# Experts of a routed feed-forward layer: padding rows left out of the gathers and scatter-adds, gathered rows turned in the rounded format, gather issued first

## The chip, the core and the metric

The kernel runs on one core of a Trainium2 chip. Five engines with their own instruction queues share one SBUF: TensorE (PE in the profile, its weight loads PEld), VectorE (DVE), ScalarE (ACT), GpSimd (POOL) and the queue that issues plain transfers (SP). Semaphores are the only order between them. The metric is device microseconds of one execution, from three runs; one more execution was recorded by the hardware profiler, and all rows below come from it.

## What is computed

The reference is one gated layer: cross-attention, and then a feed-forward part with a shared expert and 32 routed ones. The change touches the routed experts only:

```python
idx, w = _route(xf, Wr, br)                      # 2048 tokens, 6 experts of 32 each
gate = jnp.zeros((T, E), w.dtype).at[jnp.arange(T)[:, None], idx].add(w)

def step(acc, ew):                               # over the 32 experts
    w1, w2, g = ew                               # 256 x 512, 512 x 256, one gate per token
    h = jnp.square(jax.nn.relu(xf @ w1.T)) @ w2.T
    return (acc + g[:, None] * h, None)
```

A token's gate is zero for all experts but six, so 2048 x 6 = 12,288 rows of tokens have to go through an expert.

## The kernel before

The stages follow each other, each in a block that all engines leave together: `project` (queries, keys, values), `attend` (beside it, the experts' weights are turned into `wt_scr`), `mix` (output projection, normalisation, shared expert, gates; it writes the normalised rows with their 32 gates, 544 values each, into `xn_scr`), `route`, `experts` and `finish`.

**route** (line 1267) gives each expert whole blocks of 128 rows, 128 blocks in all, or 16,384 rows for 12,288 that are needed. Its last steps turn the plan into a table of 128 rows x 128 blocks on VectorE (lines 1478 to 1482). `row_token` is the row of `xn_scr` to be gathered, where a padding row, which belongs to no token, is given row 0. `row_sum` is the row of `sums_scr` to be added to, where a padding row gets one of 128 dump rows behind the 2048 real ones (`nobody`, line 1480). GpSimd waits for `row_token` and issues the first three gathers (line 1337).

**experts** (line 1488) runs through 128 blocks in steps; the engines work on different blocks of a step, tied by semaphores. In step s:

- PE multiplies block s with the first weights (`e_h`, lines 1625 to 1627). Full precision is made of two rounded parts, hi and lo, and three products: lo x hi, hi x hi, hi x lo. There are 4 x 3 products of 256 columns. Then it turns the hidden rows of block s-1 (`turn_h`, line 1647, two 128 x 128 pieces), turns the gathered rows of block s+2 (`turn_x`, line 1619, four pieces), and multiplies block s-2 with the second weights (`e_y`, 2 x 3 products of 512 columns). A turn is a transpose on PE: the piece is loaded as weights, and the 128 x 128 identity is streamed against it, here both in plain fp32.
- ACT makes relu (line 1564) and square, and the hi parts of what was turned; it also makes the hi part of a quarter of a later expert's weights.
- DVE makes the lo parts (`hT_lo` line 1594, `xT_lo` line 1588), multiplies `e_y` by the gate (line 1601, into one of four buffers `y`; it waits on `added` until the scatter-add that used the buffer has landed), and makes the lo part of a quarter of the weights (line 1264). PE waits for whole weights on `w_low` at each fourth block (line 1634).
- SP loads those weights from `wt_scr` in quarters of 256 KB, one for each block (line 1245).
- POOL issues, for each block b, the scatter-add of `y` (line 1543: 128 rows of 2,048 bytes) and then the gather for block b+8 into one of eight buffers `xg` (line 1547: 128 rows of 2,176 bytes). The scatter-add waits for `y_kept` and for the one two blocks earlier to have landed, since each token's sum lies in one of two copies of `sums_scr` by the parity of the block:

```python
pool.wait_ge(y_kept, b + 1)
wait(pool, added[b % 2], 16 * (b // 2))
pool.indirect_dma_start(out=sums_scr[b % 2], ... row_sum[:, b:b + 1] ..., compute_op=ALU.add).then_inc(added[b % 2], 16)
n = b + GATHERS
if n < BLOCKS:
    pool.indirect_dma_start(out=xg[b % GATHERS][:], ... row_token[:, n:n + 1] ...).then_inc(x_in[b % GATHERS], 16)
```

**finish** (line 1666) loads the two copies, adds them and stores the result, once the last scatter-add has landed. Other names of the change: `constants` (line 1716) makes the identity `ident` on POOL ahead of everything.

Of the kernel before, what the change touches and what calls it, by code (L numbers as in the profile page):

```python
# [1266 lines left out]
def route(nc, sem, chosen, xn_scr, wt_scr, w_raw, w_in, w_hi, w_lo, w_high, w_low, xg, x_in, row_token, row_sum, block_plan, block_expert, expert_at, ident):  # L1267
# [6 lines left out]
    with ExitStack() as es:  # L1274
# [24 lines left out]
        nobody, sum_f, token_f = (sb(n, [P, BLOCKS]) for n in ("nobody", "sum_f", "token_f"))  # L1299
# [12 lines left out]
        own_done, own_spread, order_done = (sem(f"r_{n}") for n in ("own_done", "own_spread", "order_done"))  # L1312

        with nc.Block() as block:
# [7 lines left out]
            @block.gpsimd  # L1322
            def _(pool):
                pool.memset(ones[:], 1.0)
                pool.memset(before_mask[:], 1.0).then_inc(consts, 1)
                pool.iota(tile_i[:], pattern=[[P, NT]], base=0, channel_multiplier=0)
                pool.iota(block_i[:], pattern=[[0, 1]], base=0, channel_multiplier=1)
                pool.iota(token_i[:], pattern=[[P, NT]], base=1, channel_multiplier=1)
                pool.iota(number_i[:], pattern=[[1, P]], base=0, channel_multiplier=0)
                pool.iota(dump_i[:], pattern=[[0, 1]], base=NT * P + 1, channel_multiplier=1).then_inc(consts, 1)  # L1330
                pool.wait_ge(consts, 1)

                pool.affine_select(out=before_mask[:], in_=before_mask[:], compare_op=ALU.is_ge, fill=0.0, base=-1,
                                   pattern=[[1, P]], channel_multiplier=-1).then_inc(consts, 1)
# [36 lines left out]
            def _(dve):  # L1371
# [116 lines left out]
def experts(nc, sem, wt_scr, w_raw, w_in, w_hi, w_lo, w_high, w_low, xn_scr, xg, x_in, sums_scr, row_token, row_sum, block_plan, block_expert, expert_at, ident):  # L1488
# [3 lines left out]
    with ExitStack() as es:  # L1492
# [34 lines left out]
        with nc.Block() as block:  # L1527
# [5 lines left out]
            @block.gpsimd  # L1533
            def _(pool):

                for n in range(FIRST, GATHERS):
                    pool.indirect_dma_start(out=xg[n][:], out_offset=None, in_=xn_scr,
                                            in_offset=bass.IndirectOffsetOnAxis(ap=row_token[:, n:n + 1], axis=0),
                                            compute_op=ALU.bypass).then_inc(x_in[n], 16)
# [45 lines left out]
            def _(dve):  # L1585
# [4 lines left out]
                def body(s, r, u):  # L1590
                    i = r % 2
                    if has(s, 1):
                        dve.wait_ge(h_high, s)
                        dve.tensor_tensor(hT_lo[1 - i][:], turn_h[:, 0:HID], f32(hT_hi[1 - i][:]), ALU.subtract).then_inc(h_low, 1)  # L1594
                    if has(s, -2):
                        low_x(s + 2, i)
                    if has(s, 2):
                        dve.wait_ge(y_done, s - 1)
                        wait(dve, added[i], 16 * (DEEP // 2 * u + (r - 2) // 2 + 1 - DEEP // 2))
                        expert = dve.value_load(block_expert[0:1, s - 2:s - 1], min_val=0, max_val=EXPERTS - 1)  # L1600
                        dve.tensor_scalar(y[(s - 2) % DEEP][:], y_ps[i][:], xg[(s - 2) % GATHERS][:, bass.ds(expert + DIM, 1)], None,  # L1601
                                          ALU.mult).then_inc(y_kept, 1)
# [113 lines left out]
def constants(nc, sem, ident):  # L1716
    steps = sem("c_steps")
    with nc.Block() as block:
        @block.gpsimd
        def _(pool):  # L1720
            pool.memset(ident[:], 0.0).then_inc(steps, 1)
            pool.wait_ge(steps, 1)
            pool.affine_select(out=ident[:], in_=ident[:], compare_op=ALU.not_equal, fill=1.0, base=0,
                               pattern=[[-1, P]], channel_multiplier=1).then_inc(steps, 1)
            pool.wait_ge(steps, 2)


def program(nc, x, ctx_1024, fside_BxSx2_0, g_xattn, g_ffn, L0_xattn_Wq, L0_xattn_Wkv, L0_xattn_Wout, L0_xattn_bout,
            L0_ffn_Wr, L0_ffn_br, L0_ffn_W1, L0_ffn_W2, L0_ffn_Ws1, L0_ffn_Ws2, out):
    with ExitStack() as es:  # L1730
# [10 lines left out]
        constants(nc, sem, ident)  # L1741
# [22 lines left out]
        row_token, row_sum = (es.enter_context(nc.sbuf_tensor(n, [P, BLOCKS], mybir.dt.int32)) for n in ("row_token", "row_sum"))  # L1764
# [4 lines left out]
        xg = [es.enter_context(nc.sbuf_tensor(f"xg{i}", [P, ROW], F32)) for i in range(GATHERS)]  # L1769
# [4 lines left out]
        route(nc, sem, chosen, xn_rows, wt_scr, w_raw, w_in, w_hi, w_lo, w_high, w_low, xg, x_in, row_token, row_sum, block_plan, block_expert, expert_at, ident)  # L1774
        experts(nc, sem, wt_scr, w_raw, w_in, w_hi, w_lo, w_high, w_low, xn_rows, xg, x_in, sums_scr, row_token, row_sum, block_plan, block_expert, expert_at, ident)
# [24 lines left out]
```

## Time and profile before

| | |
|---|---|
| three runs: median (lowest to highest) | 1461.55 us (1459.91 to 1464.97) |
| the profiled execution: its time, its span | 1462.28 us, 1460.6 us |
| expert stage, first turn on PE to its last product | 944 to 1411 us |
| busy share over the span: PE, PEld, DVE, ACT, POOL | 87%, 62%, 66%, 49%, 37% |
| DMA queue of POOL (all stages): packets, MB, share of the 16 engines | 32,672, 82.33, 27.0% |
| relu of `e_h`, line 1564: count, idle of ACT ahead of it, put down to PE | 128, 194.0 us |

The span is the time from the first to the last instruction. A busy share is an average over stages with different limits, so a stage is read by itself: what each engine was busy there, and which wait ends last. Matmuls are pipelined; the durations of neighbours overlap, and what one costs is the distance between starts. The profile puts a wait down to the semaphore that came last; "issue" is time in which it shows none.

### The profile page before, as it was taken

What the parts mean: (1) busy time and instruction counts of PE and PEld (TensorE: products, weight loads), DVE (VectorE), ACT (ScalarE), POOL (GpSimd) and SP (SyncE); (2) the same over time, 40 slices, a digit from 0 to 9 for tenths busy, and PEclk for the clock granted to TensorE, in tenths of its full rate; (3) what the DMA queues carried; (4) which work ended last, traced back from release to release, by engine and by line L of the source; (5) the groups of instructions that cost most, each with busy time, mean ns of one, the idle gap of its engine ahead of it and who ended that gap; (6) DMA issues with size and microseconds to landing.
All of it is one profiled execution on the core that took longest, in us unless ns stands there. A gap on an engine that the chain in (4) does not pass through costs nothing. (4 is left out here: it accounts for less than half of the span.)

```text
span 1460.6 us, 27153 instructions
## 1 busy us (share of the span) xinstructions
PE 1277.6 (87%) x7520; PEld 901.1 (62%) x7521; DVE 963.0 (66%) x1870; ACT 713.5 (49%) x1280; POOL 538.8 (37%) x460
## 2 busy tenths in 40 slices
PE   4998799999999999957999843599999999999960
PEld 4787344444444444425777633498888888988850
DVE  6875567777777777717665459866666666667633
ACT  3333177777777777742222201065555555555520
POOL 2333122212221212121121210257677777777740
PEclk9999589999999999978999966899999999999985
DMA  6778678878998999544333111199999999999969
GB/s 201 195 204 221 189 207 216 206 206 240 208 217 225 224 222 207 159 150 145 119 107 114 52 50 58 53 238 217 222 228 215 223 224 225 224 217 224 163 95 345
DMA packets 190989, 272.11 MB, mean 186 GB/s; under 512 B 39584, under 2 KB 107168, under 8 KB 186816
## 3 DMA queue, kind: packets, MB, share of 16 engines
q1 hardware_dynamic: 155936, 184.70, 45.6%
q0 software_dynamic: 32672, 82.33, 27.0%
q10 hardware_dynamic: 2304, 4.20, 0.7%
q8 instruction: 30, 0.49, 0.2%
q14 instruction: 47, 0.39, 0.1%
HBM read 160.79 MB, written 109.84 MB: 185 GB/s over the span
## 5 line engine op out<-in xcount | busy, mean ns | idle before, releaser
L673 DVE TENSOR_REDUCE a_tops<-a_top_ps 128x1 f32<-128x512 f32 x512 | 329.7, 686 | 127.8 <-PE a_top_ps L734 127.8
L627 ACT ACTIVATE a_probs<-a_logit_ps 128x1024 f32<-128x1024 f32 x256 | 257.6, 1024 | 70.0 <-PE a_logit_ps L744 68.7
L1543 POOL DMA_INDIRECT sums_scr<-e_y,row_sum x128 | 202.3, 1580 | 89.9 <-DMA sums_scr<-e_y,row_sum 39.6
L734 PE MATMUL a_top_ps<-k_op,q_op 48*128 48x512 f32 x512 | 187.2, 519 | 3.5 <-DVE a_tops L673 3.4
L597 POOL TENSOR_TENSOR a_less_hi<-a_minus,a_one 4x512 fp32r<-4x512 f32 x32 | 33.0, 1030 | 358.8 <-ACT a_minus L633 358.8
L1625 PE MATMUL e_h_ps<-w_hi,e_xT_lo 128*128 x512 | 150.1, 293 | 2.3 <-issue 1.0
L734 PEld LDWEIGHTS a_top_ps<-k_op,q_op 48*128 48x128 f32 x512 | 79.2, 190 | 117.8 <-DVE a_tops L673 79.4
L1547 POOL DMA_INDIRECT xg<-xn_scr,row_token x120 | 136.7, 1139 | 36.6 <-issue 29.9
L1627 PE MATMUL e_h_ps<-w_lo,e_xT_hi 128*128 x512 | 145.8, 285 | 0.0
L1626 PE MATMUL e_h_ps<-w_hi,e_xT_hi 128*128 x512 | 145.6, 284 | 0.0
L1564 ACT ACTIVATE e_relu<-e_h_ps 128x256 f32<-128x256 f32 x128 | 49.3, 385 | 194.0 <-PE e_h_ps L1627 194.0
L1601 DVE TENSOR_SCALAR e_y<-e_y_ps,xg 128x512 f32<-128x512 f32 x128 | 96.1, 751 | 70.7 <-DMA sums_scr<-e_y,row_sum 52.3
L757 PE MATMUL a_av_ps<-a_probs,a_v_ones 128*32 128x512 f32 x1024 | 137.2, 608 | 1.3 <-ACT a_probs L627 0.8
L1625 PE MATMUL e_y_ps<-w_hi,e_hT_lo 128*128 x256 | 111.7, 436 | 2.9 <-issue 2.6
L1625 PEld LDWEIGHTS e_h_ps<-w_hi,e_xT_lo 128*128 128x128 f32 x512 | 98.0, 192 | 23.4 <-issue 18.9
L1258 ACT CAST w_hi<-w_raw 128x512 fp32r<-128x512 f32 x128 | 80.6, 630 | 62.7 <-DMA w_raw<-wt_scr 62.5
L644 ACT COPY a_w_turned<-a_turn_ps 128x512 f32<-128x512 f32 x128 | 74.0, 578 | 63.3 <-PE a_turn_ps L725 50.3
L1594 DVE TENSOR_TENSOR e_hT_lo<-e_turn_h,e_hT_hi 128x256 fp32r<-128x256 f32 x128 | 54.4, 425 | 74.4 <-ACT e_hT_hi L1571 74.0
L1627 PE MATMUL e_y_ps<-w_lo,e_hT_hi 128*128 x256 | 100.9, 394 | 0.0
L1626 PE MATMUL e_y_ps<-w_hi,e_hT_hi 128*128 x256 | 100.1, 391 | 0.0
L1626 PEld LDWEIGHTS e_h_ps<-w_hi,e_xT_hi 128*128 128x128 f32 x512 | 98.4, 192 | 2.3
L1627 PEld LDWEIGHTS e_h_ps<-w_lo,e_xT_hi 128*128 128x128 f32 x512 | 98.4, 192 | 0.0
(304 smaller groups left out, 2544.2 us busy)
## 6 DMA issues: line engine op xcount, KB each, us to landing
wt_scr<-a_w_turned SPq DMA_DIRECT2D x32, 1024.0 KB, 4.2
w_raw<-wt_scr SPq DMA_DIRECT2D x128, 256.0 KB, 5.2
w_raw<-in_L_ffn_W SPq DMA_DIRECT2D x32, 512.0 KB, 4.7
a_w_raw<-in_L_ffn_W SPq DMA_DIRECT2D x32, 512.0 KB, 4.9
q_op<-qT_scr SPq DMA_DIRECT2D x192, 64.0 KB, 4.4
k_op<-kT_scr SPq DMA_DIRECT2D x192, 64.0 KB, 4.6
sums_scr<-m_zeros POOLq DMA_DIRECT2D x18, 256.0 KB, 2.3
p_x<-in_x SPq DMA_DIRECT2D x4, 1024.0 KB, 11.1
```

The lines of the kernel that those rows point to most:

```text
L627: act.activation(probs[s % 2][:, 2 * slot:2 * slot + 2, :].rearrange("p j q -> p (j q)"), logit_ps[slot][:], ACT.Exp, scale=1.0 / math.sqr ...
L644: act.copy(w_turned[j // 4][:, j % 4 * 512:(j % 4 + 1) * 512], turn_ps[:]).then_inc(unit_kept, 1)
L673: dve.reduce_max(tops[i][:, head, c:c + 1], top_ps[odd][:], AX.X).then_inc(top_found, 1)
L734: pe.matmul(top_ps[odd][:], q_op[i][rows, pair, c * P:(c + 1) * P], k_op[i][rows, pair, :], start=True, stop=True).then_inc(top_scored, 1)
L757: last = pe.matmul(av_ps[32 * j:32 * (j + 1), :], v_ones[i][:, c, QUAD * quad + j, :], probs[s % 2][:, j, :], start=(c == 0), stop=(c == T ...
L1258: act.copy(w_hi[chunk_of(u, c)], w_raw[u % W_RAW][:, chunk_of(0, c)[2]]).then_inc(w_high, 1)
L1543: pool.indirect_dma_start(out=sums_scr[b % 2], out_offset=bass.IndirectOffsetOnAxis(ap=row_sum[:, b:b + 1], axis=0), in_=y[b % DEEP][:], i ...
L1547: pool.indirect_dma_start(out=xg[b % GATHERS][:], out_offset=None, in_=xn_scr, in_offset=bass.IndirectOffsetOnAxis(ap=row_token[:, n:n + 1 ...
L1601: dve.tensor_scalar(y[(s - 2) % DEEP][:], y_ps[i][:], xg[(s - 2) % GATHERS][:, bass.ds(expert + DIM, 1)], None, ALU.mult).then_inc(y_kept, 1)
L1625: pe.matmul(out, lo, w_high_part, start=first, stop=False)
L1626: pe.matmul(out, hi, w_high_part, start=False, stop=False)
L1627: return pe.matmul(out, hi, w_low_part, start=False, stop=last)
```

## The change

Four things are done together.

1. The gathers and scatter-adds get a bound of 2047 on their row numbers, and a row beyond it is left out of the transfer instead of being an error. One table is left: `row_token` now holds what `row_sum` held, so padding rows have numbers from 2048 up and are neither gathered nor added. Since a buffer's padding rows are then not written, POOL clears the eight `xg` in `route` ahead of the first gather.
2. `xg` is declared in the rounded format fp32r (fp32 with a shorter mantissa, that of the products of `e_h` and `e_y`), and `turn_x` multiplies it as such against `ident_r`, a rounded copy of the identity, into a PSUM tile seen as fp32r. Four turns of each block change format; `turn_h` stays in fp32. ACT makes `ident_r` in `constants`.
3. In the loop over blocks POOL issues the gather for block b+8 first and the scatter-add of block b behind it; the gather waits for `y_kept` alone.
4. `token_f` and a cast go from the end of `route`; the first gather waits for three DVE instructions instead of two.

```diff
@@ route, POOL
+                for i in range(GATHERS):
+                    pool.memset(f32(xg[i][:]), 0.0).then_inc(xg_cleared, 1)
+                pool.wait_ge(xg_cleared, GATHERS)
                 pool.wait_ge(tokens_done, 1)
                 for i in range(FIRST):
-                    pool.indirect_dma_start(out=xg[i][:], out_offset=None, in_=xn_scr,
+                    pool.indirect_dma_start(out=f32(xg[i][:]), out_offset=None, in_=xn_scr,
                                             in_offset=bass.IndirectOffsetOnAxis(ap=row_token[:, i:i + 1], axis=0),
-                                            compute_op=ALU.bypass).then_inc(x_in[i], 16)
+                                            compute_op=ALU.bypass, bounds_check=NT * P - 1, oob_is_err=False).then_inc(x_in[i], 16)
@@ route, DVE
-                then(dve.tensor_scalar(token_f[:], tokens, 1.0, 0.0, ALU.subtract, ALU.max))
-                dve.tensor_copy(row_token[:], token_f[:]).then_inc(tokens_done, 1)
                 then(dve.tensor_scalar(nobody[:], tokens, 0.0, dump[:], ALU.is_equal, ALU.mult))
                 then(dve.scalar_tensor_tensor(sum_f[:], tokens, -1.0, nobody[:], ALU.add, ALU.add))
-                then(dve.tensor_copy(row_sum[:], sum_f[:]))
+                dve.tensor_copy(row_token[:], sum_f[:]).then_inc(tokens_done, 1)
@@ experts, POOL
                 for b in range(BLOCKS):
                     pool.wait_ge(y_kept, b + 1)
-                    wait(pool, added[b % 2], 16 * (b // 2))
-                    pool.indirect_dma_start(out=sums_scr[b % 2], out_offset=bass.IndirectOffsetOnAxis(ap=row_sum[:, b:b + 1], axis=0),
-                                            in_=y[b % DEEP][:], in_offset=None, compute_op=ALU.add).then_inc(added[b % 2], 16)
                     n = b + GATHERS
                     if n < BLOCKS:
-                        pool.indirect_dma_start(out=xg[b % GATHERS][:], out_offset=None, in_=xn_scr,
+                        pool.indirect_dma_start(out=f32(xg[b % GATHERS][:]), out_offset=None, in_=xn_scr,
                                                 in_offset=bass.IndirectOffsetOnAxis(ap=row_token[:, n:n + 1], axis=0),
-                                                compute_op=ALU.bypass).then_inc(x_in[b % GATHERS], 16)
+                                                compute_op=ALU.bypass, bounds_check=NT * P - 1, oob_is_err=False).then_inc(x_in[b % GATHERS], 16)
+                    wait(pool, added[b % 2], 16 * (b // 2))
+                    pool.indirect_dma_start(out=sums_scr[b % 2], out_offset=bass.IndirectOffsetOnAxis(ap=row_token[:, b:b + 1], axis=0),
+                                            in_=y[b % DEEP][:], in_offset=None, compute_op=ALU.add, bounds_check=NT * P - 1, oob_is_err=False).then_inc(added[b % 2], 16)
@@ experts, PE
-                        last = pe.transpose(turn_x[i][:, k * P:(k + 1) * P], xg[r][:, k * P:(k + 1) * P], ident[:])
+                        last = pe.transpose(turn_x[i][:, k * P:(k + 1) * P].bitcast(F32R), xg[r][:, k * P:(k + 1) * P], ident_r[:])
@@ constants
+        @block.scalar
+        def _(act):
+            act.wait_ge(steps, 2)
+            act.copy(ident_r[:], ident[:])
@@ program
-        xg = [es.enter_context(nc.sbuf_tensor(f"xg{i}", [P, ROW], F32)) for i in range(GATHERS)]
+        xg = [es.enter_context(nc.sbuf_tensor(f"xg{i}", [P, ROW], F32R)) for i in range(GATHERS)]
```

The order of POOL's instructions in the loop over blocks, before (`sums_scr0` and `sums_scr1` are the two copies, `e_y0` to `e_y3` the buffers `y`):

```order
L1537 DMA xg7<-xn_scr,row_token 128x544
L1543 DMA sums_scr0<-e_y0,row_sum 2176x512 [waits e_y_kept]
L1547 DMA xg0<-xn_scr,row_token 128x544
L1543 DMA sums_scr1<-e_y1,row_sum 2176x512 [waits e_y_kept]
L1547 DMA xg1<-xn_scr,row_token 128x544
L1543 DMA sums_scr0<-e_y2,row_sum 2176x512 [waits e_added0,e_y_kept]
L1547 DMA xg2<-xn_scr,row_token 128x544
```

and in the changed kernel:

```order
L1538 DMA xg7<-xn_scr,row_token 128x544
L1545 DMA xg0<-xn_scr,row_token 128x544 [waits e_y_kept]
L1549 DMA sums_scr0<-e_y0,row_token 2176x512
L1545 DMA xg1<-xn_scr,row_token 128x544 [waits e_y_kept]
L1549 DMA sums_scr1<-e_y1,row_token 2176x512
L1545 DMA xg2<-xn_scr,row_token 128x544 [waits e_y_kept]
L1549 DMA sums_scr0<-e_y2,row_token 2176x512 [waits e_added0]
```

Each pair has changed places: the wait for `e_y_kept` is now the gather's, the wait for the landing of an earlier scatter-add is the scatter-add's alone and stands behind the gather.

The end of `route` on VectorE, before:

```order
L1473 TENSOR_SCALAR block_plan<-r_slot 1x128 [waits r_slot_turned]
L1474 CAST block_expert<-r_slot 1x128
L1478 TENSOR_SCALAR r_token_f<-r_table 128x128 [waits r_tabled]
L1479 CAST row_token<-r_token_f 128x128 [waits r_step]
L1480 TENSOR_SCALAR r_nobody<-r_table,r_dump 128x128
L1481 SCALAR_TENSOR_TENSOR r_sum_f<-r_table,r_nobody 128x128 [waits r_step]
L1482 CAST row_sum<-r_sum_f 128x128 [waits r_step]
```

and in the changed kernel:

```order
L1476 TENSOR_SCALAR block_plan<-r_slot 1x128 [waits r_slot_turned]
L1477 CAST block_expert<-r_slot 1x128
L1481 TENSOR_SCALAR r_nobody<-r_table,r_dump 128x128 [waits r_tabled]
L1482 SCALAR_TENSOR_TENSOR r_sum_f<-r_table,r_nobody 128x128 [waits r_step]
L1483 CAST row_token<-r_sum_f 128x128 [waits r_step]
```

`row_token`, for which the first gather waits, is the third instruction behind the table instead of the second; two instructions are gone.

## Rows read from the trace of the kernel before

**Rows 1.** Busy time by stage; columns: window, length, busy us per engine, clock, DMA, GB/s.

```profile
core 0: us, PE busy (x) PEld busy (x) DVE busy (x) ACT busy (x) POOL busy (x), PEclk, DMA share, GB/s
...
944.00:1411.00 467.00, 460.58 (x3071) 410.38 (x3069) 310.58 (x503) 261.54 (x632) 340.65 (x251) 0.99 0.96 213
...
```

**Rows 2.** The same view of two stretches of 100 us of the expert stage.

```profile
...
1100.00:1200.00 100.00, 99.10 (x663) 87.60 (x662) 67.82 (x110) 57.60 (x139) 75.05 (x56) 1.00 0.98 220
...
1300.00:1400.00 100.00, 99.53 (x674) 89.35 (x673) 64.97 (x106) 54.14 (x134) 75.21 (x55) 1.00 0.94 190
...
```

**Rows 3.** All instructions of line 1564, one relu per block.

```profile
...
L1564 ACT ACTIVATE e_relu<-e_h_ps x128: 384/385/388, 949.0 to 1405.2; 128x256 f32<-128x256 f32 x128
...
```

**Rows 4.** TensorE's timeline through one block; columns: start us, us, operation.

```profile
...
1106.44 0.38 PE L1647 MATMUL e_turn_h<-ident,e_squared 128*128 128x128 f32 x2
1106.66 0.60 PE L1619 MATMUL e_turn_x<-ident,xg 128*128 128x128 f32 x4
1107.02 0.48 PE L1625 MATMUL e_y_ps<-w_hi,e_hT_lo 128*128 x1
1107.33 0.40 PE L1626 MATMUL e_y_ps<-w_hi,e_hT_hi 128*128 x1
...
1108.47 0.28 PE L1625 MATMUL e_h_ps<-w_hi,e_xT_lo 128*128 x1
...
1109.91 0.27 PE L1647 MATMUL e_turn_h<-ident,e_squared 128*128 128x128 f32 x1
...
```

**Rows 5.** TensorE's timeline: four turns of 4 columns, twelve full-precision products.

```profile
...
303.59 0.60 PE L703 MATMUL a_turn_ps<-ident,a_tops 128*4 128x128 f32 x4
...
919.19 1.60 PE L1360 MATMUL r_table<-r_at_block,r_at_row 128*128 128x128 f32 x12 [0.80 <-DVE r_at_row L1470]
...
```

**Rows 6.** Weight loads by line; duration ns min/median/max.

```profile
...
L703 PEld LDWEIGHTS a_turn_ps<-ident,a_tops x128: 82/85/127, 168.4 to 620.3; 128*4 128x4 f32 x128
...
L1619 PEld LDWEIGHTS e_turn_x<-ident,xg x512: 138/140/231, 943.4 to 1398.9; 128*128 128x128 f32 x171
...
L1625 PEld LDWEIGHTS e_h_ps<-w_hi,e_xT_lo x512: 186/188/337, 946.0 to 1404.5; 128*128 128x128 f32 x171
...
L1360 PEld LDWEIGHTS r_table<-r_at_block,r_at_row x192: 186/192/333, 897.5 to 934.9; 128*128 128x128 f32 x192
...
```

**Rows 7.** GpSimd's groups, 960 to 1410 us; busy us, mean ns, idle before.

```profile
...
L1543 POOL DMA_INDIRECT sums_scr<-e_y,row_sum x126 | 199.2, 1581 | 87.5 <-DMA sums_scr<-e_y,row_sum 39.6 <-issue 30.7 <-DVE e_y L1601 17.3
...
L1547 POOL DMA_INDIRECT xg<-xn_scr,row_token x120 | 136.7, 1139 | 36.6 <-issue 29.9 <-DMA sums_scr<-e_y,row_sum 6.7
...
```

**Rows 8.** Who waited for whom, 960 to 1410 us: total, times, longest.

```profile
...
DVE e_y L1601 <- DMA sums_scr<-e_y,row_sum: 52.3, 96, 2.0
...
PEld e_h_ps L1625 <- issue: 17.9, 48, 0.7
...
```

**Rows 9.** Lines 1543 and 1547; duration ns min/median/max, and landing.

```profile
...
L1543 POOL DMA_INDIRECT sums_scr<-e_y,row_sum x128: 1542/1577/1808, 958.5 to 1414.0; - x128
...
DMA to landing us min/median/max: 4.6/5.9/7.9
...
L1547 POOL DMA_INDIRECT xg<-xn_scr,row_token x120: 992/998/1522, 960.6 to 1391.3; - x120
...
```

**Rows 10.** The last scatter-add and the first load behind it.

```profile
...
1414.03 1.55 POOL L1543 DMA_INDIRECT sums_scr<-e_y,row_sum  x1 [1.35 <-DVE e_y L1601]
...
1424.04 0.34 SPq L1690 DMA_DIRECT2D o_even<-sums_scr  x1
...
```

**Rows 11.** Timelines of GpSimd, VectorE and ScalarE: route's end, the program's start.

```profile
...
936.11 1.03 POOL L1337 DMA_INDIRECT xg<-xn_scr,row_token  x1 [63.76 <-DVE row_token L1479]
...
935.75 0.34 DVE L1480 TENSOR_SCALAR r_nobody<-r_table,r_dump 128x128 f32<-128x128 f32 x1
...
2.16 1.28 ACT L225 ACT_TABLE_LOAD   x1 [2.16 <-PEq L1718]
...
```

**Rows 12.** The tensor load of PE's sequencer on line 1635, ahead of a block's products.

```profile
...
L1635 PEldq TENSOR_LOAD <-block_plan x128: 283/467/1048, 943.5 to 1402.1; - x128
...
```

More of the change, by code:

```diff
@@ L1264, in split_low, with route @@
     dve.tensor_tensor(w_lo[chunk_of(u, c)], w_raw[u % W_RAW][:, chunk_of(0, c)[2]], f32(w_hi[chunk_of(u, c)]), ALU.subtract).then_inc(w_low, 1)
-def route(nc, sem, chosen, xn_scr, wt_scr, w_raw, w_in, w_hi, w_lo, w_high, w_low, xg, x_in, row_token, row_sum, block_plan, block_expert, expert_at, ident):
+def route(nc, sem, chosen, xn_scr, wt_scr, w_raw, w_in, w_hi, w_lo, w_high, w_low, xg, x_in, row_token, block_plan, block_expert, expert_at, ident):
     with ExitStack() as es:
@@ L1298, in route @@
         dump_i, dump = sb("dump_i", [P, 1], I32), sb("dump", [P, 1])
-        nobody, sum_f, token_f = (sb(n, [P, BLOCKS]) for n in ("nobody", "sum_f", "token_f"))
+        nobody, sum_f = (sb(n, [P, BLOCKS]) for n in ("nobody", "sum_f"))
         block_i, block_f = sb("block_i", [BLOCKS, 1], I32), sb("block_f", [BLOCKS, 1])
@@ L1311, in route @@
         row_spread, tabled, slot_done, slot_turned = (sem(f"r_{n}") for n in ("row_spread", "tabled", "slot_done", "slot_turned"))
-        own_done, own_spread, order_done = (sem(f"r_{n}") for n in ("own_done", "own_spread", "order_done"))
+        own_done, own_spread, order_done, xg_cleared = (sem(f"r_{n}") for n in ("own_done", "own_spread", "order_done", "xg_cleared"))
         with nc.Block() as block:
@@ L1485, in _, with experts @@
                         split_low(dve, u, c, w_raw, w_hi, w_lo, w_high, w_low)
-def experts(nc, sem, wt_scr, w_raw, w_in, w_hi, w_lo, w_high, w_low, xn_scr, xg, x_in, sums_scr, row_token, row_sum, block_plan, block_expert, expert_at, ident):
+def experts(nc, sem, wt_scr, w_raw, w_in, w_hi, w_lo, w_high, w_low, xn_scr, xg, x_in, sums_scr, row_token, block_plan, block_expert, expert_at, ident, ident_r):
     with ExitStack() as es:
@@ L1600, in body @@
                         expert = dve.value_load(block_expert[0:1, s - 2:s - 1], min_val=0, max_val=EXPERTS - 1)
-                        dve.tensor_scalar(y[(s - 2) % DEEP][:], y_ps[i][:], xg[(s - 2) % GATHERS][:, bass.ds(expert + DIM, 1)], None,
+                        dve.tensor_scalar(y[(s - 2) % DEEP][:], y_ps[i][:], f32(xg[(s - 2) % GATHERS][:, bass.ds(expert + DIM, 1)]), None,
                                           ALU.mult).then_inc(y_kept, 1)
@@ L1713, in _, with constants @@
                 act.wait_ge(stored, 16 * NT)
-def constants(nc, sem, ident):
+def constants(nc, sem, ident, ident_r):
     steps = sem("c_steps")
@@ L1740, in program @@
         ident = es.enter_context(nc.sbuf_tensor("ident", [P, P], F32))
-        constants(nc, sem, ident)
+        ident_r = es.enter_context(nc.sbuf_tensor("ident_r", [P, P], F32R))
+        constants(nc, sem, ident, ident_r)
         qT_scr, kT_scr = (nc.dram_tensor(f"{n}T_scr", [NG, 2, P, SEQ], F32, kind="Internal").ap() for n in "qk")
@@ L1763, in program @@
             L0_ffn_br, xn_scr, sums_scr, chosen, ident)
-        row_token, row_sum = (es.enter_context(nc.sbuf_tensor(n, [P, BLOCKS], mybir.dt.int32)) for n in ("row_token", "row_sum"))
+        row_token = es.enter_context(nc.sbuf_tensor("row_token", [P, BLOCKS], mybir.dt.int32))
         block_expert = es.enter_context(nc.sbuf_tensor("block_expert", [1, BLOCKS], mybir.dt.uint16))
@@ L1773, in program @@
         xn_rows = xn_scr.rearrange("t p d -> (t p) d")
-        route(nc, sem, chosen, xn_rows, wt_scr, w_raw, w_in, w_hi, w_lo, w_high, w_low, xg, x_in, row_token, row_sum, block_plan, block_expert, expert_at, ident)
-        experts(nc, sem, wt_scr, w_raw, w_in, w_hi, w_lo, w_high, w_low, xn_rows, xg, x_in, sums_scr, row_token, row_sum, block_plan, block_expert, expert_at, ident)
+        route(nc, sem, chosen, xn_rows, wt_scr, w_raw, w_in, w_hi, w_lo, w_high, w_low, xg, x_in, row_token, block_plan, block_expert, expert_at, ident)
+        experts(nc, sem, wt_scr, w_raw, w_in, w_hi, w_lo, w_high, w_low, xn_rows, xg, x_in, sums_scr, row_token, block_plan, block_expert, expert_at, ident, ident_r)
         finish(nc, sem, sums_scr, out)
```

4 lines of the change are left out of this document (2 added, 2 removed).

## The prediction

> **What bounds the kernel now.** I read the table of windows by stage first. The change touches little outside the expert stage, and there PE is busy 460.58 of 467 us at a granted clock of 0.99, while the 16 DMA engines are busy 96% of it [rows 1]. Two resources are nearly full, so the question is which one sets the pace. DMA's share does not settle it: in two stretches of 100 us the share falls from 0.98 to 0.94 and PE gets through 663 and then 674 products, at 24 a block 27.6 and 28.1 blocks, or 3.62 and 3.56 us each [rows 2]. A few per cent of DMA are worth at most 0.06 us a block.
>
> The pace itself is read from the relus, one a block: (1405.2 - 949.0) / 127 = **3.592 us a block** [rows 3]. PE's timeline of one block without a stall gives the **floor: 1109.91 - 1106.44 = 3.47 us** from one block's first `turn_h` to the next one's [rows 4]. The 0.122 us between them, 15.5 us over 127 blocks, are stalls. They come from several places: PE's weight loads wait 17.9 us at "issue" ahead of `e_h` [rows 8], where PE's sequencer has a tensor load of 0.28 to 1.05 us [rows 12]; DVE waits 52.3 us, 96 times, for a scatter-add to land before it may overwrite `y` [rows 8], and it makes `w_low` behind that. So PE's own work makes 97% of the pace, and an edit counts in full only if it shortens PE's work.
>
> GpSimd is next. Its two instructions of a block take 1.581 and 1.139 us, and the 29.9 us of "issue" ahead of the gathers are some 0.30 us each over about 100 of them [rows 7]. With that ahead of either one, POOL needs 1.58 + 1.14 + 0.60 = **3.33 us a block**, 0.14 less than PE's floor.
>
> **The change, part by part.**
>
> *Four turns in the rounded format.* Four `turn_x` span 0.60 us, of which the last one's latency is 0.27 (a single turn has it), so they start (0.60 - 0.27) / 3 = 0.109 us apart [rows 4]. Turns of only 4 columns of weights also span 0.60 [rows 5], so the 128 identity columns that are streamed cost this, not the load of weights. In the rounded format 256 columns take 1.44 / 12 = 0.120 us in `e_h` (from 1108.47 to 1109.91, 12 products), and 512 columns take about 0.23 in `e_y` (the line drawn from 256 to 512 columns; two of its products' starts stand in [rows 4]). Carried on to 128 columns that line gives 0.064. The other side of a turn is its load. A turn's load of 128 columns takes 140 ns, one of 4 columns 85, so 124 columns cost 55 ns; but a load for a product takes 188 ns in the rounded format and 192 in plain fp32, 103 more than the 4 columns [rows 6]. In both formats of products it is 103, and only turns show 55: it goes with the operation, not with the format, and the operation stays a turn. So the load is hidden, I take 0.064 and get 4 x (0.109 - 0.064) = 0.18 us a block, times 127 = **-22.9 us**. Bounds: if the load is that of a product, a turn takes 0.103 and the gain is 0.006 x 4 x 127 = 3 us; if the load's 55 ns are the floor it is 27. Above nothing lies one reason: the twelve full-precision products of line 1360 need 1.60 us with their latency, about 0.24 for each two instructions [rows 5]; a rounded turn made in so many passes would cost 0.24 instead of 0.109, +66 us.
>
> The Trainium skill, "TensorE: Matmul & The Clock Gate", section "LDWEIGHTS (loading the stationary operand)", has the load of weights at columns / 1.2 in ns, so 107 ns for a turn of 128 columns in any format; by that the turns' term would be -1 us. The loads of products here agree with it (103 ns for 124 columns), those of the turns (55 ns) do not [rows 6].
>
> *Padding rows left out.* 16,384 - 12,288 = 4,096 rows, a quarter, move no more, each way. Since PE sets the pace, this pays only through stalls. Bounds: nothing, or the 0.06 us of [rows 2] for each block, 7.6 us. On the other side the bounded instructions have no row here. POOL must compare rows now, or has fewer to write. Their nearest rows are the unbounded ones: 1.54 to 1.81 us and 0.99 to 1.52 us [rows 9]. At the medians POOL still fits (3.33). With both at their longest it takes 1.81 + 1.52 + 0.60 = 3.93, 0.34 over the pace, +43 us. I take the medians, as the number of rows that are listed is unchanged.
>
> *Gather ahead of the scatter-add.* The gather now waits for `y_kept` alone, and the 39.6 us that POOL waited for an earlier landing ahead of a scatter-add [rows 7] can lie beside the gather. What is queued behind it: the scatter-add comes 1.14 + 0.30 = 1.44 us later behind `y_kept`. It has 0.30 of issue of its own and lands 5.9 us after its start [rows 9], so y's buffer is free 7.6 us behind `y_kept`, and DVE wants it four blocks on, at 14.4: covered by 6.8 us as long as POOL keeps up. Where POOL is behind, DVE's 96 waits (0.54 us each [rows 8]) grow, `w_low` behind them comes late, and PE waits for it at each fourth block: at worst 32 x 1.44 = +46 us. The scatter-add also waits for the one two blocks earlier: landing 5.9 against 2 x 3.41 = 6.8, covered by 0.9 us. I take 0 for it.
>
> *The stalls.* Shorter turns bring PE's floor to 3.47 - 0.18 = 3.29, so POOL at 3.33 and the sequencer's loads come nearer; less DMA works the other way. I keep the 15.5 us of stalls as they are (bounds: gone, -15.5, though POOL then holds 3.33; or POOL's own pace, below). Period: 3.29 + 0.12 = **3.41**.
>
> *Once only.* The last blocks of the plan hold only padding (counted from the routing that the reference makes of these inputs), so their scatter-adds have nothing to move: from its start at 1414.03 to the first load of `finish` at 1424.04 are 10.0 us, of which 5.9 are landing and 1.55 POOL's own [rows 9, 10]. I take -2, of bounds 0 and -4.4. `ident_r` adds a table load of ScalarE ahead of the first barrier (1.28 us for the one now there [rows 11]); +0.4, of bounds 0 and 1.3. The eight clearings lie in the 63.76 us that POOL idles ahead of the first gather [rows 11]. `row_token` comes one DVE instruction of 0.34 us later [rows 11], and two others go that stood ahead of the weights' split: 0.
>
> **Sum:** 1462.28 (the profiled execution) - 22.9 - 2 + 0.4 = 1437.8. That execution is 0.7 us above the median of 1461.55, so the forecast is 1461.55 - 24.5 = **1437**.
>
> **The rivals.**
>
> 1. *The turn is no faster:* its load, at 103 ns, paces it. For it: every rounded load in this trace takes 188 ns. Against it: turns are the one operation with short loads. It gives -2 for the turns, half of the 7.6 for DMA, -2 and +0.4: 1461.5 - 7.4 = **1454**. The rule of the page quoted above says this one too.
>
> 2. *GpSimd takes over.* POOL at 3.33, plus the 17.3 us that it waits for DVE's `e_y` (0.14 a scatter-add [rows 7]), gives 3.47: -0.12 x 127 = -15.5, in all **1444**. For it: PE's floor falls to 3.29, below POOL's work. Against it: at 3.41 POOL still has 0.08 us to spare.
>
> 3. *The stalls go too:* with a quarter of the rows gone and gathers ahead, DVE and `w_low` are never late, and the pace is POOL's 3.33: -0.26 x 127 = -33, in all **1427**. Against it: most of PE's own stalls are of its sequencer [rows 8, 12], which the change leaves alone.
>
> 4. *Slower: the bounded instructions are longer on POOL.* At the longest rows, 3.93 us a block, +43: **1503**. It decides from the point where POOL's two take over 3.59, that is 0.13 us more each than now. For it: bounds are new work at each of 128 rows. Against it: no row of theirs.
>
> 5. *Slower: y's buffers come free late*, by the 1.44 us of the gather now ahead, and PE waits for `w_low` at 32 places: -24.5 + 46 gives **1483**. It needs POOL to be behind by the 6.8 us of cover. The 96 waits speak for it, their longest of 2.0 us [rows 8] against.
>
> 6. *Slower: the rounded turn takes more passes*, +66 - 2 + 0.4: **1526**. Against it: the rounded products show one pass for 256 columns.
>
> That rows beyond the bound still move would be rival 1 or the forecast without its DMA relief, by some us.
>
> **How the numbers follow.** Chances: forecast 0.38, rival 1 0.25 (its rows are as near as mine), rival 2 0.12, rival 3 0.09, rival 4 0.07, rival 5 0.05, rival 6 0.04. The range goes from 1420 (rival 3 with the turns at their bound of 27 us and POOL at 3.28, between its median and its shortest rows [rows 9]) to 1458 (rival 1 without DMA relief); outside lie rivals 4 to 6, 0.16. A measurement of this kernel tells 0.3%, 4.4 us, from no change. Faster than that: forecast, rivals 2 and 3 and three quarters of rival 1, 0.78. Within: 0.06. Slower: 0.16.
>
> **What would show it.** The turns: four `turn_x` should span 0.27 + 3 x 0.064 = 0.46 us; 0.60 says rival 1, 0.9 rival 6. Their loads' row should stay near 140 ns; 188 says rival 1. The relus should stand 3.41 apart. POOL's two instructions should keep 1.58 and 1.14; 1.71 and 1.27 are the point of rival 4, and POOL busy over 95% of the stage with PE waiting for `x_in` or DVE for landings is rival 2 or 5. DVE's wait of 52.3 us for landings should not grow. The bytes of POOL's queue should fall by about a quarter in the expert stage; if they don't, no rows are skipped. The forecast is wrong if the floor of a block in PE's timeline is not 3.29 us, or if stalls over it differ from 0.12 us by more than half.

## The result, and the profile after

The changed kernel takes **1449.77 us** (median of 5, 1447.70 to 1451.32) beside 1464.97 (5 runs, 1459.91 to 1466.24) of the kernel before: ratio **0.9903**, 95% interval 0.9877 to 0.9928, or 14.2 us less by that ratio. The forecast was 1437, 24.5 less, in a range from 1420 to 1458. So the sign and the range held, and the size was 1.7 times too large.

The profiled execution is the one of 1449.77 us, span 1448.1. First the windows of the expert stage (columns as in [rows 1]), then the relus and the DMA queue of GpSimd (packets, MB, share of the 16 engines):

```profile
...
944.00:1411.00 467.00, 447.67 (x3072) 401.73 (x3072) 310.80 (x504) 261.38 (x632) 343.98 (x254) 0.98 0.82 179
1100.00:1200.00 100.00, 99.36 (x689) 89.21 (x689) 70.48 (x115) 59.16 (x144) 77.20 (x59) 1.00 0.93 207
1300.00:1390.00 90.00, 88.56 (x621) 80.45 (x621) 59.78 (x97) 49.57 (x122) 70.81 (x51) 1.00 0.68 129
...
```

The last of these stretches before the change:

```profile
...
1300.00:1390.00 90.00, 89.53 (x604) 80.08 (x603) 59.72 (x98) 49.70 (x122) 69.13 (x51) 1.00 0.95 195
...
```

The relus and GpSimd's queue after the change:

```profile
...
L1565 ACT ACTIVATE e_relu<-e_h_ps x128: 384/385/391, 952.6 to 1395.7; 128x256 f32<-128x256 f32 x128
...
```

```profile
...
q0 software_dynamic: 32672, 65.08, 21.8%
...
```

The relus stand (1395.7 - 952.6) / 127 = **3.489 us** apart, 0.103 less than in [rows 3]: 13.1 us over the stage. From the last relu to the end of the span it is 52.4 us, 3.0 less (1448.1 - 1395.7, beside 1460.6 - 1405.2). The first relu comes 3.6 us later; 2.7 of that were there before the table of `route` was begun (executions of kernels with the same code up to there differ by as much), and 0.9 come between the table and the first relu. -13.1 - 3.0 + 3.6 = -12.5 is the difference of the two spans. GpSimd's queue moved 65.08 MB instead of 82.33 in the same number of packets, and the DMA share of the window from 944 to 1411 us fell from 0.96 to 0.82 (the changed kernel's last product lies 9.5 us ahead of the window's end). PE's gain does not follow that share: from 1100 to 1200 us, where it fell from 0.98 to 0.93, PE got through 689 products instead of 663, 3.9% more, and from 1300 to 1390, where it fell from 0.95 to 0.68, through 621 instead of 604, 2.8% more.

PE's timeline of one block, and the weight loads of the turns:

```profile
...
1107.52 0.38 PE L1648 MATMUL e_turn_h<-ident,e_squared 128*128 128x128 f32 x2
1107.66 0.53 PE L1620 MATMUL e_turn_x<-ident_r,xg 128*128 128x128 f32 x4
1108.03 0.47 PE L1626 MATMUL e_y_ps<-w_hi,e_hT_lo 128*128 x1
1108.33 0.39 PE L1627 MATMUL e_y_ps<-w_hi,e_hT_hi 128*128 x1
...
1109.54 0.38 PE L1626 MATMUL e_h_ps<-w_hi,e_xT_lo 128*128 x1
...
```

```profile
...
L1620 PEld LDWEIGHTS e_turn_x<-ident_r,xg x512: 137/141/223, 947.4 to 1389.5; 128*128 128x128 f32 x171
...
```

From the first `turn_h` to the first product of `e_y` it is 1108.03 - 1107.52 = 0.51 us, where [rows 4] have 0.58: the shorter turns are there, by 0.07 us, not by 0.18. In the records the four turns of a typical block start 0.14, 0.065 and 0.084 us apart, and `e_y` 0.087 behind the last. The loads kept their 141 ns, as forecast. The median distance of blocks, from first `turn_h` to first `turn_h`, fell from 3.487 to 3.409 us: this is PE's floor in the changed kernel, 0.078 lower.

GpSimd's two instructions with their bound, and the waits from 960 to 1390 us (total, times, longest):

```profile
...
L1545 POOL DMA_INDIRECT xg<-xn_scr,row_token x120: 1007/1057/1567, 962.2 to 1381.0; - x120
...
```

```profile
...
L1549 POOL DMA_INDIRECT sums_scr<-e_y,row_token x128: 1545/1580/2067, 963.5 to 1404.1; - x128
...
```

```profile
...
DVE e_y L1602 <- issue: 48.6, 116, 0.9
...
PEld e_h_ps L1626 <- issue: 16.6, 41, 1.0
...
DVE e_y L1602 <- DMA sums_scr<-e_y,row_token: 1.2, 3, 0.4
...
```

The bounded gather takes 1057 ns at the median instead of 998, the scatter-add 1580 instead of 1577. DVE's wait ahead of `e_y` seems to have gone from "DMA" (52.3 us in [rows 8]) to "issue" (48.6). It is the same idle time under another name, as will be seen.

### The profile page after: what moved, and what is told of

The parts are those of the page before. It is cut to its first block and busy times, and to the rows that moved or that the text cites. A ratio compares the mean times of both kernels' runs of the same rounds, so it can differ in the third digit from the quotient of the medians.

```text
span 1448.1 us, 27299 instructions
## 1 busy us (share of the span) xinstructions
PE 1268.1 (88%) x7520; PEld 893.2 (62%) x7521; DVE 961.7 (66%) x1868; ACT 715.2 (49%) x1282; POOL 542.7 (37%) x468
## 3 DMA queue, kind: packets, MB, share of 16 engines
q0 software_dynamic: 32672, 65.08, 21.8%
## 5 line engine op out<-in xcount | busy, mean ns | idle before, releaser
L1549 POOL DMA_INDIRECT sums_scr<-e_y,row_token x128 | 204.0, 1594 | 68.6 <-issue 29.5
## 6 DMA issues: line engine op xcount, KB each, us to landing
p_x<-in_x SPq DMA_DIRECT2D x4, 1024.0 KB, 12.5
```

## The experiments

**Each part alone, and in pairs.** The three parts (turns T, padding left out S, order of GpSimd W) make eight kernels; six of them were built from the other two. Each edit puts back or takes over the lines of the diff above. For T alone the line that matters is:

```diff
-                        last = pe.transpose(turn_x[i][:, k * P:(k + 1) * P], xg[r][:, k * P:(k + 1) * P], ident[:])
+                        last = pe.transpose(turn_x[i][:, k * P:(k + 1) * P].bitcast(F32R), xg[r][:, k * P:(k + 1) * P], ident_r[:])
```

Turns alone. 

> The kernel before with the four turn_x in the rounded format and nothing else. Theory A (a rounded turn is paced by its pair of load and stream, about 0.085 us instead of 0.109, as the loads in the changed kernel's timeline stand 0.085 apart; the floor of a block falls by 0.08 us): 127 x 0.08 = 10 us less in the expert stage, 0.6 more at the start, so the ratio to the kernel before is about 0.9935 and the relus stand 3.51 apart. Theory B (the turns gain the predicted 0.18 us, but the changed kernel loses half of it to GpSimd's bounded instructions or the new order): about 20 us less, ratio 0.986, relus 3.42 apart. Theory C (the turns gain next to nothing once DMA is as full as before): ratio 0.998 or more.

Padding alone. 

> The kernel before with the padding rows left out of gathers and scatter-adds, old order, turns in plain fp32. Theory A (PE's own work sets the pace; fewer bytes shorten only some stalls and the tail): 3 us less in the tail, 0 to 3 in the stalls, 1 more ahead of the first gather, so 2 to 5 us less, ratio 0.9965 to 0.9985; DVE's waits for landings fall from 52 us to under 15, and the floor of a block stays 3.46. Theory B (the freed DMA is what made the changed kernel faster): 8 us less or more, ratio 0.9945 or lower. Theory D (bounded instructions cost POOL time that shows): 1.000 or slower.

Order alone. 

> The kernel before with the gather issued ahead of the scatter-add, nothing left out, turns in plain fp32. Theory A (cover on both sides): within 2 us, ratio 0.9985 to 1.0015; GpSimd's waits for landings ahead of its scatter-adds shrink, DVE's waits for landings grow by less than 20 us. Rival (y's buffers come free 1.44 us late): DVE's waits double and PE waits for w_low, up to 46 us more, ratio 1.01 to 1.03.

Turns and padding. 

> The changed kernel with the old order (scatter-add ahead of the gather): rounded turns and padding left out. Theory A (a second limit stands just behind PE's work, the transfers: with all rows moving a block can't go under about 3.59 us whatever PE does, and only fewer bytes let the shorter turns show): close to the changed kernel, ratio 0.990 to 0.993. Theory B (the new order is what lets the shorter turns show): 0.995, as with padding left out alone. Plain sum of the single edits (0.9995 and 0.9953): 0.995.

Turns and order. 

> The kernel before with rounded turns and the gather ahead of the scatter-add; all rows move. Theory A (transfers limit): as the turns alone, ratio 0.997 to 1.000, PE's floor down by 0.08 us a block and its stalls up by as much. Theory B (order): close to the changed kernel without its tail, ratio 0.992. Plain sum: 0.998.

Padding and order. 

> The changed kernel with plain fp32 turns. Theory A: PE's floor of 3.46 us holds it, so it stands near the kernel with padding left out alone, ratio 0.994 to 0.996, and the rounded turns are worth 3 to 6 us here, though nothing alone. Theory B: the same. Plain sum: 0.994. If it is below 0.992, the turns give nothing at all and the changed kernel's gain is DMA's and the order's.

| parts | ratio to before | 95% interval |
|---|---|---|
| T | 0.9995 | 0.9966 to 1.0023 |
| S | 0.9953 | 0.9931 to 0.9974 |
| W | 0.9986 | 0.9966 to 1.0005 |
| T, S | 0.9935 | 0.9910 to 0.9960 |
| T, W | 0.9943 | 0.9921 to 0.9965 |
| S, W | 0.9906 | 0.9881 to 0.9930 |
| T, S, W (the change) | 0.9903 | 0.9877 to 0.9928 |

Theory C of the first run was right: the turns give nothing alone. Padding alone lies between its theories A and B, and its interval reaches both; order alone fits its theory A. The mean of a part's four pairs (with it less without it) is -0.0017 for T, -0.0057 for S and -0.0036 for W, or -2.5, -8.3 and -5.3 us; by the intervals the first of these is hardly told from nothing. The theories of the pairs are not borne out: S and W without T are as fast as the change, below what either theory had, T with W (0.9943) lies between its two, and for T with S (0.9935) the interval holds both. T with S and T with W stand a little below their plain sums (0.9948 and 0.9981), which the intervals hardly tell apart. Most of the gain is that of the two parts to which the prediction gave next to nothing.

Where the turns' 10 us (0.078 x 127) go is seen in the kernel with T alone. Its relus:

```profile
...
L1564 ACT ACTIVATE e_relu<-e_h_ps x128: 383/385/388, 950.0 to 1405.1; 128x256 f32<-128x256 f32 x128
...
```

(1405.1 - 950.0) / 127 = 3.583 us, though its floor, taken here as the sum of the median steps from one product's start to the next through a block, is 3.41 (3.48 before the change). VectorE and PE (products, then weight loads) around the first `e_h` of a window of four blocks:

```profile
...
1099.32 0.75 DVE L1601 TENSOR_SCALAR e_y<-e_y_ps,xg 128x512 f32<-128x512 f32 x1 [0.98 <-issue]
1099.99 0.68 DVE L1264 TENSOR_TENSOR w_lo<-w_raw,w_hi 128x512 fp32r<-128x512 f32 x1
...
```

```profile
...
1100.99 0.40 PE L1627 MATMUL e_y_ps<-w_lo,e_hT_hi 128*128 x1
1102.14 0.38 PE L1625 MATMUL e_h_ps<-w_hi,e_xT_lo 128*128 x1 [0.76 <-DVE e_xT_lo L1588]
...
```

```profile
...
1100.76 0.19 PEld L1627 LDWEIGHTS e_y_ps<-w_lo,e_hT_hi 128*128 128x128 f32 x1
1102.13 0.19 PEld L1625 LDWEIGHTS e_h_ps<-w_hi,e_xT_lo 128*128 128x128 f32 x1 [1.19 <-issue]
...
```

This is block 44. The last `w_lo` that its window needs ends at 1099.99 + 0.68 = 1100.67. PE's sequencer waits for it (line 1634), starts its tensor load at 1100.81 (it reads from `block_plan` in which slot the block's weights lie), has it after 0.79 us, and the weights of `e_h` are loaded at 1102.13, after 1.19 us without a load. The row of the product names `e_xT_lo` as what ended the wait; the one that block 44 needs had started at 1097.65 already, and the semaphore of `w_low` is what the sequencer stood at. In 18 of the 26 windows from the fourth to the 29th that load starts 0.14 or 0.15 us behind the end of the `w_lo` needed, and so it is in 18 of 26 windows before the change. PE's sequencer was waiting for VectorE at two of three windows all along. With T alone the distance from the last `e_y` product to the first `e_h` at these windows grows from 0.34 to 0.58 us on the mean, and the "issue" ahead of the loads of `e_h` from 17.9 [rows 8] to 25.3 us: the floor fell by 0.08 us a block, and the stalls over it (what the steps take beyond their medians, 960 to 1380 us) rose from 0.14 to 0.22, of which 0.08 and 0.15 lie at `e_h`.

Much of block 44's wait is the tensor load itself, 0.79 us where the shortest take 0.28 [rows 12]. GpSimd worked on a gather during it:

```profile
...
1100.17 1.37 POOL L1547 DMA_INDIRECT xg<-xn_scr,row_token  x1 [0.30 <-issue]
...
```

So it is, for the most part, in the profiles of all 14 kernels from 960 to 1380 us. Of PE's tensor loads 1113 start while GpSimd works on a gather, and 862 of them take more than 0.35 us (0.58 at the median). Of the 1403 that start during a scatter-add 19 take as long, and 151 of the other 785 (0.29 at the median in both). Why a gather holds them is not shown.

**What paces a rounded turn.** The load of 32 columns instead of 128:

```diff
+                            last = pe.transpose(turn_x[i][0:32, k * P:(k + 1) * P].bitcast(F32R), xg[r][:, k * P:k * P + 32], ident_r[:])
```

> The changed kernel with turns that load 32 columns of each 128 as weights and stream the whole identity (96 of 128 turned columns are left out of each piece, so the experts get old values there). Theory L (a rounded turn is paced by its load, 55 ns of columns and some 30 of hand-over): the turns' starts move from 0.085 to under 0.065 apart and their loads last about 98 ns. Theory S (paced by the stream of 128 columns): the starts stay at 0.085.

```profile
...
L1623 PEld LDWEIGHTS e_turn_x<-ident_r,xg x504: 94/97/143, 949.1 to 1385.1; 128*32 128x32 f32 x168
...
```

```profile
...
1108.54 0.38 PE L1651 MATMUL e_turn_h<-ident,e_squared 128*128 128x128 f32 x2
1108.68 0.49 PE L1623 MATMUL e_turn_x<-ident_r,xg 128*32 128x128 f32 x4
1109.00 0.45 PE L1629 MATMUL e_y_ps<-w_hi,e_hT_lo 128*128 x1
...
```

With loads of 97 ns the later turns start 0.060 us apart (0.14, 0.058, 0.062 and 0.060 to `e_y`), and from `turn_h` to `e_y` it is 0.46 us instead of 0.51. So the load paces the rounded turn of 128 columns, at about 0.085 us, and the stream takes 0.060 or less. Theory L holds. The median distance of blocks fell to 3.387, yet the mean stayed at 3.48: again next to no gain (one execution took 1445.21 us).

**The two `turn_h` rounded too.** The diff is that of the turns, on line 1648, with `squared` declared in the rounded format.

> The changed kernel with the two turn_h in the rounded format as well; ScalarE writes squared rounded, so the hidden rows keep only the rounded part and hT_lo is left without content. Theory A (0.085 a rounded turn): 2 x 0.024 x 127 = 6 us less than the changed kernel, about 20 less than before, ratio 0.986, relus 3.44 apart. Theory B (the predicted 0.064 a turn was right and something else holds the pace): the same period as the changed kernel, ratio 0.990.

Ratio 0.9901 (0.9871 to 0.9930), the changed kernel's own within the intervals; the median distance of blocks fell to 3.365, the mean of the relus only to 3.481. As its theory B had it, something else holds the pace; but not because 0.064 a turn was right.

**`w_lo` ahead of `e_y`.** In VectorE's step:

```diff
                         low_x(s + 2, i)
+                    split_u, split_c = (s + 1) // WINDOW + 2, (s + 1) % WINDOW
+                    if split_u < EXPERTS:
+                        split_low(dve, split_u, split_c, w_raw, w_hi, w_lo, w_high, w_low)
                     if has(s, 2):
...
                     body(s, s % DEEP, s // DEEP)
-                    u, c = (s + 1) // WINDOW + 2, (s + 1) % WINDOW
-                    if u < EXPERTS:
-                        split_low(dve, u, c, w_raw, w_hi, w_lo, w_high, w_low)
```

With the whole change. 

> The changed kernel with VectorE making w_lo ahead of e_y in each step instead of behind it. Theory W (PE's wait for w_low at each fourth block is what holds the pace; w_lo is late since it stands behind e_y, which waits for PE's y, for a landing and for its own register load): the waits at the fourth blocks shrink, the first weight load of e_h there comes less than 0.3 us late on the mean, and the shorter turns show at last: 5 to 10 us less than the changed kernel, ratio 0.983 to 0.987. Theory D (VectorE as a whole, or transfers, hold the pace): the waits move to other places, ratio 0.989 to 0.992.

With T alone. 

> The kernel before with rounded turns and w_lo ahead of e_y; all rows move, old order. Theory W: what the turns alone did not give (0.9995) comes out, about 10 us less than before or more, ratio 0.990 to 0.994. If it is as low as the run with the whole change and w_lo first, the padding and the order of GpSimd paid only by way of w_low. Theory D: 0.997 to 1.000.

With nothing else. 

> The kernel before with w_lo ahead of e_y and nothing else. Theory W: PE's floor stays 3.46 us a block, the waits at the fourth blocks go (about 25 ns a block here by the starts of e_h, and what follows from them): 3 to 8 us less, ratio 0.9945 to 0.998. Theory D: 0.999 to 1.001.

Ratios: 0.9904 (0.9868 to 0.9940), 1.0037 (1.0015 to 1.0060), 1.0034 (1.0010 to 1.0057). Theory W fell as it stood: the first run is where its theory D had it, the other two are slower than either theory. The wait itself went: the `w_lo` needed now ends 0.19 us or more, 1.15 to 1.40 at the median, ahead of the sequencer's load in the windows from the fourth to the 29th. But the stall at `e_h` stayed (the table below), and in the run with T alone another wait came to it (waits from 960 to 1390 us):

```profile
...
PEld e_turn_x L1619 <- DMA xg<-xn_scr,row_token: 11.6, 11, 2.4
PE e_turn_x L1619 <- DMA xg<-xn_scr,row_token: 9.0, 9, 2.1
...
```

PE waits 11.6 us for gathered rows, 11 times, up to 2.4 us; the two lines show the same waits, ahead of the weight loads and ahead of the products behind them. GpSimd starts a gather 3.9 us after the end of the `e_y` of its step there (3.5 before the change), since the scatter-add and its wait for a landing come first. In the run with T and W it is 0.33 us, and PE lost nothing to gathers. So the last run joined the two:

**Turns, order and `w_lo` first; all rows move.** 

> The kernel before with rounded turns, the gather ahead of the scatter-add and w_lo ahead of e_y; all rows move. In the run with turns and new order PE lost next to nothing to late gathers (the 16-block means of that stall are 0), and 70 to 160 ns a block at the fourth blocks; in the run with turns, old order and w_lo first the gathers were late instead. Theory W2 (the wait for w_low and late gathers are the two limits, each hides the other): with both gone the ratio is 0.985 to 0.990, 5 to 13 us below the run with turns and new order (0.9943). Theory D (the limit that made f2 slow is the transfers themselves): gathers come late here too, ratio 0.994 or more.

**1438.42 us** (median of 5), ratio **0.9840** (0.9819 to 0.9860): faster than both kernels, and than forecast for this run. Its relus, its window from 960 to 1380 us, what PE still waits for, and its tensor loads ahead of `e_h` (beside [rows 12]):

```profile
...
L1564 ACT ACTIVATE e_relu<-e_h_ps x128: 377/384/387, 950.8 to 1382.6; 128x256 f32<-128x256 f32 x128
...
```

```profile
...
960.00:1380.00 420.00, 418.83 (x2945) 385.43 (x2944) 298.32 (x484) 249.49 (x606) 324.61 (x243) 1.00 0.99 225
...
```

```profile
...
PEld e_y_ps L1625 <- issue: 2.7, 7, 0.7
...
PEld e_h_ps L1625 <- issue: 0.9, 3, 0.5
...
```

```profile
...
L1635 PEldq TENSOR_LOAD <-block_plan x128: 283/287/800, 945.1 to 1378.9; - x128
...
```

(1382.6 - 950.8) / 127 = **3.400 us** a block: PE's floor, with "issue" ahead of `e_h` down to 0.9 us. The DMA share is 0.99 at 225 GB/s. Theory D is out: the transfers are not what held the kernel before, and leaving a quarter of the rows out is not needed for this speed. Against the run with T and `w_lo` first, the new order alone is worth 0.020 (1.0037 to 0.9840), some 29 us, though alone it gave 0.0014.

Two waits, for `w_low` and for rows, do not account for that. The stalls of whole blocks from 960 to 1380 us, in us a block (ahead of `e_h` and in it, of `e_y`, of the turns), and PE's tensor loads ahead of `e_h`:

| kernel | `e_h` | `e_y` | turns | loads begun during a gather | mean load, us |
|---|---|---|---|---|---|
| before | 0.08 | 0.04 | 0.01 | 70 of 116 | 0.51 |
| T | 0.15 | 0.05 | 0.02 | 50 of 116 | 0.47 |
| W | 0.14 | 0.00 | 0.00 | 102 of 116 | 0.63 |
| T, W | 0.17 | -0.01 | 0.00 | 96 of 118 | 0.57 |
| the change | 0.08 | 0.02 | 0.00 | 62 of 120 | 0.45 |
| `w_lo` first | 0.08 | 0.03 | 0.06 | 63 of 115 | 0.52 |
| T, `w_lo` first | 0.12 | 0.06 | 0.11 | 53 of 114 | 0.50 |
| the change, `w_lo` first | 0.06 | 0.04 | 0.03 | 56 of 119 | 0.43 |
| T, W, `w_lo` first | 0.00 | 0.02 | 0.00 | 10 of 123 | 0.31 |

With `w_lo` first and nothing else the wait for `w_low` is gone, and `e_h` loses as much as before. The new order alone takes the stalls of the turns and of `e_y` away and puts them on `e_h`, whose tensor loads now nearly all fall into gathers. Only the last run has no `w_lo` that comes late, no late rows and loads ahead of `e_h` outside the gathers (its loads ahead of `e_y` fall into gathers instead, 57 of 123, which costs little). It took all three away at once; what each is worth by itself was not tried.

## Why the prediction was right in its sign and off in its size

- **"PE's own work makes 97% of the pace, so an edit counts in full only if it shortens PE's work."** This is the step that failed. PE's floor was read rightly (3.47, then 3.41), but shortening it did not shorten the block. What stood behind it was named (`w_low` behind `e_y`) and taken as a constant of 15.5 us. Here the stalls are not a constant: with the turns alone they grew by 0.08 us a block, as much as PE's floor fell. Of the forecast 22.9 us of the turns 10 were on PE's floor, and about 2.5 in the time. By the prediction's own sign it is wrong there too: the floor is 3.41 us and not 3.29. That the total fell into the range is in part luck, as padding and order, priced at 2 us together, brought most of it.
- **The turns' 0.064 us** was mis-sized. The operation's short load was right (141 ns), and that 55 ns of it would lie hidden was not: a load paces each turn at about 0.085, as the run with 32 columns showed. The Trainium skill, "TensorE: Matmul & The Clock Gate", section "Back-to-back issue gap", has about 81 ns for each pair of load and product at 128 columns; an estimate by that figure is 4 x (0.109 - 0.081) x 127 = 14 us of floor, and the measured 10 are near it. The rule that the prediction quotes from the Trainium skill, same page, section "LDWEIGHTS (loading the stationary operand)", loads at columns / 1.2 in ns, makes an estimate of 107 ns for a turn; the rounded turns stood 85 apart.
- **Padding left out:** the transfers' relief was bounded at 0 to 7.6 us and taken as nothing beside 2 in the tail; the tail gave 3.0, and the whole part 8.3 on the mean of its pairs. In the run with padding alone the stalls fell by 4.4 us from 960 to 1380, of `e_y` and of the turns, not of `e_h`, and the tail by 2.9. The bounded instructions cost GpSimd 59 and 3 ns, far below the 0.13 us at which rival 4 would have decided.
- **Order:** taken as 0, measured 5.3 on the mean. The cover of 6.8 us for y's buffer holds for the order alone, where a scatter-add starts 1.8 us behind its `e_y`, as forecast. In the change itself it starts 4.8 behind, and the cover is smaller: the change's trace shows no landings, but in the run with `turn_h` rounded too, which has the same order, the closest landing came 0.8 us ahead of the `e_y` that needed it. Rival 5 fell all the same, as VectorE waited only 1.2 us for landings. With all rows moving the gathers start 3.2 us earlier behind their `e_y`, in the change only 0.4, and PE waited for rows no more than 1.6 us before. What the prediction missed is that the order also moves the gathers against PE's tensor loads; how the 5.3 us come of it is not shown.
- **DVE's 52.3 us of waits "for a scatter-add to land"** were misread. Before the change a scatter-add starts 1.63 us after the end of its `e_y` (2.80 at most) and lands 6.02 later (7.91 at most), so even the latest pair, 10.7 us, is in time for the `e_y` four blocks on, which starts 4 x 3.59 - 0.75 = 13.6 us after. Read block by block, each landing came 4.5 us ahead of that `e_y` or more. The landing had come; the idle time ends at the instruction that loads the expert's number (line 1600), which the wait stands ahead of. That it is this load was not tried by itself. That the idle time stayed at 50 us, now called "issue", fits it.
- **Once only:** the first gather came 1.1 us later relative to the table, not 0, and VectorE's first instruction of `project` 0.6 us later (11.99 instead of 11.39), not 0.4.

```profile
...
939.89 1.19 POOL L1340 DMA_INDIRECT xg<-xn_scr,row_token  x1 [60.91 <-DVE row_token L1483]
...
```

```profile
...
937.97 0.35 DVE L1481 TENSOR_SCALAR r_nobody<-r_table,r_dump 128x128 f32<-128x128 f32 x1 [1.31 <-PE r_table L1363]
...
938.68 0.23 DVE L1483 CAST row_token<-r_sum_f 128x128 int32<-128x128 f32 x1
...
```

Here `row_token` ends at 938.68 + 0.23 = 938.91, 0.94 us behind the start of `r_nobody`, and the gather starts 0.98 later (before: 0.56 and 0.27).

- **Rivals:** 1 asked for loads of 188 ns and a span of 0.60; neither came. 2 (GpSimd takes over) gives 1444, 3 gives 1427, and the measured time lies between those of 2 and 1, but neither mechanism was seen: PE waited for no gathered row from 960 to 1390 us, and VectorE 1.2 us for landings. 4, 5 and 6 are out. The 3.33 us of rival 2 are 3.32 by the figures that were added up.

What stays open: why leaving the padding out costs when `w_lo` is first and the gather too (0.9904 with it, 0.9840 without, the one difference between those two kernels). The place is in the table: with the padding left out 56 of 119 loads ahead of `e_h` begin during a gather, without 10 of 123. In the kernels with S and W GpSimd starts a scatter-add 4.7 to 5.4 us after its `e_y`, more than a block behind; in those with W and all rows, 1.8 to 2.5. Why it falls behind there was not tried.

## What to carry to other kernels

An engine that is busy 98% of a stage is only the bound if no other engine holds it at a regular place. Before costing an edit, look at every n-th block, where a wait for another engine recurs, and ask whether its release comes within a fraction of a microsecond of its use in most of them: then a shorter floor may only lengthen the wait. When a wait is taken away and the stall stays, read the rest of the path from the release to the work, here a load by the engine's sequencer, and what the other engines do during it. And an edit that gives nothing alone may be worth much beside a second one, so such edits have to be tried together before one of them is dismissed.

## What the runs showed of the hardware

- A rounded turn of 128 columns is paced by its load: 0.085 us at 128 columns of weights; at 32, with the same stream, the turns stood 0.060 apart. Loads of a turn took 97 ns at 32 columns and 141 at 128, and 188 for a product's 128 in the same format.
- A sequencer's tensor load that began while GpSimd worked on a gather took 0.58 us at the median on PE and 0.55 on VectorE (862 of 1113 and 213 of 263 over 0.35 us); during a scatter-add it took 0.29 on both (19 of 1403 and 43 of 1107 over 0.35; 14 profiles, 960 to 1380 us).
- The stage ran at a DMA share of 0.99 and 225 GB/s with no wait of PE for gathered rows, at 3.40 us a block; the share was 0.97 from 960 to 1380 us in the kernel before, at 3.59.
- An indirect gather with a bound cost GpSimd 59 ns more (1057 beside 998 ns at the median; 1052 to 1058 for the last eight, where the plan ends in padding), and the queue moved as many packets in all (32,672) with 21% fewer bytes.
